# A 1,024-token transformer step on eight cores: queries of the last cross-attention from two products

## The chip, the cores and the metric

The kernel runs on all 8 cores of one Trainium2 chip. Its time is the device time of the slowest core, in microseconds. Three runs of the kernel before took 190.12, 190.78 and 191.88 us (median 190.78). One more execution was recorded by the hardware profiler; it took 189.95 us, with a span of 188.2 us from the first to the last instruction of its slowest core, core 4. All matrices are float32.

## The reference, cut to what matters

Two blocks follow each other on `x` (2 batches, 1,024 tokens, 256 features) with a context of 64 tokens. Block 0 is a cross-attention with adaptive layer norm. Block 1 is:

```python
xn = ada_ln(x, t_emb, ln1_g, ln1_b, aff1_w, aff1_b)
x = x + mha(xn, xn, xn, sa_...)          # self-attention, 16 heads of 16
x = x + mha(x, u, u, ca_...)             # cross-attention on the context u
xn = ada_ln(x, t_emb, ln2_g, ln2_b, aff2_w, aff2_b)
h = jax.nn.gelu(xn @ ffn_w1 + ffn_b1, approximate=False)
x = x + (h @ ffn_w2 + ffn_b2)
```

with `mha`: Q = q_in Wq + bq, K and V alike, softmax(Q K^T / 4) V, and `out @ ow + ob`. The place of the change is between the second and the third line. With attn the normalised output of the self-attention, Wo its output matrix, x1 the rows that enter it, the queries are

Q = (x1 + attn Wo + bo) Wq + bq, which equals (x1 + bo) Wq + attn (Wo Wq) + bq.

## The kernel before, in words

A batch belongs to four cores; each core keeps all 1,024 tokens of its batch for keys and values and owns 256 of them (two tiles of 128, `OB` = 2), for which it computes the result. Features lie in two blocks of 128 (`DB` = 2). Nothing plans the work: each engine's instructions are written out in order, and named semaphores join them. PE is TensorE, DVE VectorE, ACT ScalarE, POOL GpSimd, SP the queue that issues most transfers.

**Self-attention.** The 16 heads go in four groups (`NG`), each in eight steps of 128 keys (`TB`), 32 steps in all. In a step PE makes two tiles of transposed scores (`sa_weights`, L715) into four banks of PSUM, `T_BANKS`; ACT takes exponentials (L1394) into `probs`; every second step PE multiplies two earlier steps' exponentials by the values (`sa_attend`, L725). The maxima of the softmax come from a second set of score tiles (`sa_scores`, L701), which DVE reduces (L1138), one instruction a tile. Their first 24 stand ahead of the loop, the last 40 go two a step through steps 0 to 19. They and the small jobs (turning maxima L708, turning a group's output L734) share a ring of three banks, `J_BANKS`, of which a job waits for the one three before it.

Ahead of the loop, PE makes the last scores of that first set with matmuls of no use between them (`keep_clock`, L573), which write to a bank that nobody reads; DVE ends that stretch with the context's values (L1054), for which PE waits.

**Between the attentions.** After the last step the last group's output is evicted, turned (L734), normalised by DVE (L1157, L1160, the tile `attn`, printed as `w_q`), and turned to features-first (L833); ACT copies it to `aT`, printed as `w_p` (L1403). Half of that, features of the first two groups, was done in the loop: turned at step `EARLY_TURN` = 24 (L807), copied by ACT (L1398), and for the first tile multiplied by Wo at step 28 (L740).
**Cross-attention.** ACT adds the bias and rounds (`qoT` high part, L1412), DVE takes the rest (low part, L1198), PE makes scores from three products of the parts (L860), DVE takes maxima (L1205), PE turns those (L873), ACT copies them (L1418), and PE makes transposed weights (L866), subtracts the maxima by a matmul (L901) and the rest follows: exponentials, sums, values, output projection, layer norm and the FFN (L929, L939).

SP issues in its own order; before the loop it copies keys and queries into stacked tiles `ka` (L283) and `qm` (L303), and waits there for the parts to be ready.

Of the kernel before, what the change touches and what calls it, by code (L numbers as in the profile page):

```python
# [40 lines left out]
EARLY_TURN = 24  # L41
# [26 lines left out]
def build(nc, t, out):  # L68
    with ExitStack() as ctx:
# [65 lines left out]
        attn = w_q0[:]  # L135
        aT = w_p0[:]
        x2T, xh2 = w_kv0[:, 0, :].rearrange("p (d n) -> p d n", d=DB), w_kv0[:, 1, :].rearrange("p (i n) -> p i n", i=OB)
        v_grp = w_ada[:].rearrange("p a k n -> p (a k n)").rearrange("p (t h n) -> p t h n", t=TB, h=H)
# [18 lines left out]
        def bank(c, k):  # L157
# [38 lines left out]
        x2T_full, x2T_ready, cq_full, cq_high, cq_low = (  # L196
            sem("x2T_full"), sem("x2T_ready"), sem("cq_full"), sem("cq_high"), sem("cq_low"))
# [57 lines left out]
        SO_BANKS = (J_BANKS[JOB["out", 1] % len(J_BANKS)], T_BANKS[3])  # L255
# [5 lines left out]
        def _(sp):  # L261
# [46 lines left out]
            queries(1)  # L308
            stack(1, range(2), k_high, k_low)
# [19 lines left out]
        def _(pool):  # L329
# [110 lines left out]
            pool.wait_ge(x2T_full, OB)  # L440
# [8 lines left out]
        def _(pe):  # L449
# [287 lines left out]

            def project_attention(d, i):
# [75 lines left out]
            keep_clock(3, T_BANKS[0])  # L814
# [15 lines left out]
            keep_clock(4, T_BANKS[2])  # L830
            pe.wait_ge(sa_job_taken, len(JOBS))
            for i in range(OB):
                nc.tensor.transpose(ps[:, T_BANKS[i], 0:P], attn[:, i, P:D], ident).then_inc(aT_full, 1)  # L833
            keep_clock(2, T_BANKS[2])
            for i in range(OB):
                if i == 1:
                    project_attention(0, i)
                pe.wait_ge(aT_ready, i + 2)
                project_attention(1, i).then_inc(so_full, 1)
            keep_clock(2, T_BANKS[2])  # L840
# [5 lines left out]
            keep_clock(1, T_BANKS[2])  # L846
            for i in range(OB):
                pe.wait_ge(x2T_ready, i + 1)
                for o in range(DB):
                    for d in range(DB):  # L850
                        last = nc.tensor.matmul(ps[:, 2 * i + o, 0:P], w_ca[:, 0, d, o * P:(o + 1) * P],  # L851
                                                x2T[:, d, i * P:(i + 1) * P], start=(d == 0), stop=(d == DB - 1))
                    last.then_inc(cq_full, 1)
            pe.wait_ge(kbd_high, 2)
            pe.wait_ge(kbd_low, 2)
            for i in range(OB):
                for d in range(DB):
                    pe.wait_ge(cq_low, i * DB + d + 1)
                    for k, (l, r) in enumerate(PRODUCTS):
                        last = nc.tensor.matmul(ps[:, 4 + 2 * i + d, :], qoT[:, l, d, i * P:(i + 1) * P],  # L860
                                                kbd[:, 1, r, d, :], start=(k == 0), stop=(k == len(PRODUCTS) - 1))
                    last.then_inc(cs_full, 1)
            def weights_own(p):

                for n, (l, r) in enumerate(PRODUCTS):
                    nc.tensor.matmul(ps[:, 4 + p // 2, p % 2 * OWN:(p % 2 + 1) * OWN],  # L866
                                     kbd[:, 1, l, p // PB, p % PB * P:(p % PB + 1) * P], qoT[:, r, p // PB, :],
                                     start=(n == 0), stop=False)

            FIRST_WEIGHTS = ((0, 2), (4, 6))  # L870
            for i in range(OB):
                pe.wait_ge(cmax_done, (i + 1) * DB)
                nc.tensor.transpose(ps[0:H, i, 0:P], negmax[:, 0, i, :], ident).then_inc(cmaxT_full, 1)  # L873
                for p in FIRST_WEIGHTS[i]:
                    weights_own(p)
# [18 lines left out]
            pe.wait_ge(vbd_ready, 2)  # L894
            for u in range(NP // 2):
                for p in (2 * u, 2 * u + 1):
# [4 lines left out]
                    last = nc.tensor.matmul(ps[:, 4 + u, p % 2 * OWN:(p % 2 + 1) * OWN], pick[:, p, :], maxT[:, 0, 0:OWN], start=False, stop=True)  # L901
# [43 lines left out]
        def _(dve):  # L945
# [218 lines left out]

            for u in range(EARLIEST):
# [11 lines left out]
            for g in range(NG):  # L1177
                for kb in range(TB):
# [4 lines left out]
                    if kb == TURN_MAX and g + 1 < NG:  # L1183
                        sa_take_maxima(g + 1)
                    if kb == TURN_OUT and g > 0:
                        sa_normalise(g - 1)
            sa_normalise(NG - 1)

            dve.wait_ge(own_biased, 1)
            for i in range(OB):  # L1190
                dve.wait_ge(so_full, i + 1)
                nc.vector.tensor_tensor(x_tok[:, i], ps[:, SO_BANKS[i], 0:D], x_tok[:, i], ALU.add).then_inc(x2_ready, 1)  # L1192

            for i in range(OB):
                for o in range(DB):
# [3 lines left out]
                        out=qoT[:, 1, o, i * P:(i + 1) * P], in0=ps[:, 2 * i + o, 0:P], scalar=vec[:, at:at + 1],  # L1199
                        in1=qoT[:, 0, o, i * P:(i + 1) * P].bitcast(F32), op0=ALU.add,  # L1200
                        op1=ALU.subtract).then_inc(cq_low, 1)
            for i in range(OB):
                for d in range(DB):
                    dve.wait_ge(cs_full, i * DB + d + 1)
                    nc.vector.tensor_reduce(negmax[:, 0, i, d * HB:(d + 1) * HB],  # L1205
                                            ps[:, 4 + 2 * i + d, :].rearrange("p (h k) -> p h k", k=LK),
                                            AX.X, ALU.max, negate=True).then_inc(cmax_done, 1)
            for n, (d, first, last) in enumerate(((0, 0, OB), (1, 0, 1), (1, 1, 2))):
# [51 lines left out]
        def _(act):  # L1260
# [112 lines left out]
            context_keys(1)  # L1373

# [26 lines left out]
            for i in range(OB):  # L1401
                act.wait_ge(aT_full, i + 2)
                nc.scalar.activation(aT[:, 1, i * P:(i + 1) * P], ps[:, T_BANKS[i], 0:P], ACT.Copy).then_inc(aT_ready, 1)  # L1403
            for i in range(OB):
                act.wait_ge(x2T_full, i + 1)
                nc.scalar.activation(x2T[:, :, i * P:(i + 1) * P], ps[:, 4 + i, 0:D].rearrange("p (d n) -> p d n", d=DB),  # L1406
                                     ACT.Copy).then_inc(x2T_ready, 1)
            for i in range(OB):
                for o in range(DB):
                    act.wait_ge(cq_full, i * DB + o + 1)  # L1410
                    at = VCOL["L1_xcond_ca_qb"] + o
                    nc.scalar.activation(qoT[:, 0, o, i * P:(i + 1) * P], ps[:, 2 * i + o, 0:P], ACT.Identity,  # L1412
# [3 lines left out]
            for i in range(OB):  # L1416
                act.wait_ge(cmaxT_full, i + 1)
                nc.scalar.activation(maxT[0:H, 0, i * P:(i + 1) * P], ps[0:H, i, 0:P], ACT.Copy).then_inc(cmaxT_ready, 1)  # L1418
            for u in range(NP // 2):
                act.wait_ge(cst_full, u + 1)  # L1420
                nc.scalar.activation(probs[:, u, :], ps[:, 4 + u, :], ACT.Exp, scale=SCALE).then_inc(cexp_done, 1)
# [73 lines left out]
```

## Time and profile before

| | us |
|---|---|
| runs of the kernel | 190.12, 190.78, 191.88 |
| the profiled execution | 189.95 |
| its span, slowest core (core 4) | 188.2 |
| spans of the eight cores | 185.5 to 188.2 |
| PE busy | 174.3 (93%) |
| DVE busy | 110.7 (59%) |
| ACT busy | 86.0 (46%) |
| POOL busy | 41.4 (22%) |

The last chain of work runs through PE for 79% of the span, through DVE for 11%. PE's busy time includes the matmuls of no use, so it is not all needed. Times below are counted from the span's start. In the chain of waits a row is a start, a length and what fills it; in a timeline a row adds what the engine had waited for.

### The profile page before, as it was taken

The page shows a single profiled execution, that of the slowest core. Times are in us where ns is not written, and L with a number is a line of the kernel's source. Part 1 is how long each engine was busy: PE and PEld are TensorE (multiplying, and loading weights), DVE is VectorE, ACT ScalarE, POOL GpSimd, SP SyncE. Part 2 cuts the span into 40 slices and gives each one's busy share as a digit, 9 for nine tenths or more (in the row PEclk, how much of TensorE's full clock was granted, in tenths as well). Part 3 has the DMA queues.
Part 4 walks back from the last instruction along what each step waited for, and adds up shares of the span by engine and source line. Part 5 has one row for each costly group of instructions (what it writes and reads, how often), then busy time and mean ns, then how long its engine had stood idle before and what let it go on. Part 6 is the DMA issues. An engine that isn't in the chain of part 4 may idle for free.

```text
span 188.2 us, 3091 instructions; the slowest of 8 cores (185.5 to 188.2 us)
## 1 busy us (share of the span) xinstructions
PE 174.3 (93%) x1184; PEld 117.4 (62%) x1184; DVE 110.7 (59%) x257; ACT 86.0 (46%) x178; POOL 41.4 (22%) x53
## 2 busy tenths in 40 slices
PE   6488979999999999999897999999899999999994
PEld 2154566666676785568655556556345578757994
DVE  3634996355344757578987777877610137294690
ACT  5004594704363227422304666747689523441730
POOL 1310669300000202017756010000400191005000
PEclk9958999999999999999997899999999999999999
DMA  5999677994000001668874614000000000000001
GB/s 87 296 276 345 241 170 170 343 220 107 0 0 3 0 2 28 156 155 195 200 168 108 226 25 199 2 4 0 0 4 0 2 5 0 0 0 3 0 0 56
DMA packets 7311, 17.86 MB, mean 95 GB/s; under 512 B 1440, under 2 KB 2048, under 8 KB 6784
## 3 DMA queue, kind: packets, MB, share of 16 engines
q1 hardware_dynamic: 6928, 15.50, 31.2%
q0 software_dynamic: 288, 2.10, 3.2%
q8 instruction: 9, 0.15, 0.3%
q10 hardware_dynamic: 80, 0.07, 0.1%
q14 instruction: 6, 0.05, 0.1%
HBM read 9.48 MB, written 0.26 MB: 52 GB/s over the span
## 4 chain that ended last, share of the span: by engine, by line
PE 79%; DVE 11%; DMA 4%; issue 2%; ACT 1%; SPq 0%; DVEq 0%
PE ps L715 8%; PE ps L701 8%; PE ps L725 8%; PE ps L488 6%; PE ps L500 6%; DMA w_ada<-in_w_ada 4%; PE ps L929 4%; DVE negmax_half L1138 4%; PE ps L556 4%; PE ps L565 4%; PE ps L573 3%; PE ps L939 3%; PE ps L482 2%; PE ps L546 2%; PE ps L529 2%
## 5 line engine op out<-in xcount | busy, mean ns | idle before, releaser
L1138 DVE TENSOR_REDUCE negmax_half<-ps 128x1 f32<-128x512 f32 x64 | 40.2, 682 | 11.7 <-PE ps L701 11.4
L1394 ACT ACTIVATE probs<-ps 128x512 f32<-128x512 f32 x64 | 33.5, 599 | 20.3 <-PE ps L715 20.0
L701 PE MATMUL ps<-ka,qm 96*128 96x512 f32 x64 | 24.7, 454 | 0.9 <-issue 0.4
L715 PE MATMUL ps<-qm,ka 97*128 97x512 f32 x64 | 22.4, 440 | 1.2 <-issue 1.2
L701 PEld LDWEIGHTS ps<-ka,qm 96*128 96x128 f32 x64 | 12.5, 197 | 8.2 <-DVE negmax_half L1138 5.0
L725 PE MATMUL ps<-probs,w_ada 128*32 128x256 f32 x256 | 17.1, 385 | 0.0
L334 POOL TENSOR_TENSOR rstd<-spread,minus_half 128x4 f32<-128x4 f32 (+1 forms) x6 | 5.2, 867 | 54.2 <-DVE spread L982 39.3
L715 PEld LDWEIGHTS ps<-qm,ka 97*128 97x128 f32 x64 | 11.1, 197 | 8.1 <-issue 4.9
L1280 ACT ACTIVATE probs<-ps 128x512 f32<-128x512 f32 x16 | 8.5, 598 | 13.2 <-PE ps L521 13.2
L1000 DVE TENSOR_REDUCE negmax<-ps 128x16 f32<-128x1024 f32 x8 | 9.7, 1224 | 6.4 <-PE ps L500 6.1
L500 PE MATMUL ps<-kbd,qkT 128*128 128x512 f32 x48 | 12.1, 397 | 1.4 <-DVE qkT L992 1.4
L500 PEld LDWEIGHTS ps<-kbd,qkT 128*128 128x128 f32 x48 | 8.7, 188 | 4.4 <-issue 2.7
L573 PE MATMUL ps<-ka,pick 96*128 96x512 f32 x34 | 11.4, 422 | 0.0
L725 PEld LDWEIGHTS ps<-probs,w_ada 128*32 128x32 f32 x256 | 6.7, 109 | 7.4 <-ACT probs L1394 3.0
L1270 ACT ACTIVATE qkT<-ps,small 128x512 fp32r<-128x512 f32 x8 | 5.5, 685 | 12.7 <-PE ps L488 12.7
L1157 DVE RECIPROCAL rec_g<-ps 128x8 f32<-128x8 f32 x4 | 0.8, 208 | 14.5 <-PE ps L734 14.5
L348 POOL TENSOR_TENSOR x_tok<-x_tok,bc 128x512 f32<-128x512 f32 (+1 forms) x5 | 8.5, 1704 | 0.9 <-DVE w_kv L1233 0.5
L1264 ACT ACTIVATE xT<-ps,ada_b,ada_a 128x512 f32<-128x512 f32 x8 | 5.9, 772 | 5.7 <-PE ps L482 5.6
L580 PE MATMUL ps<-xT 128*128 128x512 f32 x8 | 6.8, 977 | 1.4 <-DVE xT L1058 1.4
L565 PE MATMUL ps<-w_sa,xT 128*128 128x256 f32 x32 | 8.2, 382 | 0.0
L439 POOL TENSOR_TENSOR ka<-xh,qkT 128x2048 fp32r<-128x2048 f32 x1 | 4.6, 4584 | 15.4 <-PE ps L725 15.4
L409 POOL TENSOR_TENSOR w_ada<-w_ada,bc 128x256 f32<-128x256 f32 x8 | 5.7, 731 | 10.1 <-ACT w_ada L1291 10.1
(168 smaller groups left out, 307.6 us busy)
## 6 DMA issues: line engine op xcount, KB each, us to landing
ka<-qkT SPq DMA_DIRECT2D x48, 128.0 KB, 2.4
w_ada<-in_w_ada SPq DMA_DIRECT2D x4, 512.0 KB, 8.3
qm<-probs SPq DMA_DIRECT2D x12, 128.0 KB, 2.4
x_tok<-in_x SPq DMA_DIRECT2D x2, 512.0 KB, 8.5
w_sa<-in_w_sa SPq DMA_DIRECT2D x1, 1024.0 KB, 15.3
w_ca<-in_w_ca SPq DMA_DIRECT2D x1, 1024.0 KB, 6.3
xT<-in_w POOLq DMA_DIRECT2D x1, 1024.0 KB, 5.3
xh<-in_w POOLq DMA_DIRECT2D x1, 1024.0 KB, 5.2
```

Source lines behind the costliest of these rows:

```text
L348: nc.gpsimd.tensor_tensor(rows, rows, bc[:, BROAD.index(name)].unsqueeze(1).to_broadcast([P, n, D]), ALU.add).then_inc(done, 1)
L488: last = nc.tensor.matmul(bank(c, 2 + o), w[:, d, o * P:(o + 1) * P], xT[:, d, c * CH:(c + 1) * CH], start=(d == 0), stop=(d == DB - 1))
L500: last = nc.tensor.matmul(bank(c, i % 2 * 2 + d), qkT[:, l, d, at:at + P], kbd[:, 0, r, d, :], start=(k == 0), stop=(k == len(PRODUCTS) - 1))
L565: last = nc.tensor.matmul(ps[:, SA_VALUE_BANKS[c][i // 2], i % 2 * D:(i % 2 + 1) * D], xT[:, d, at:at + P], w_sa[:, 2, d, :], start=(d == ...
L573: nc.tensor.matmul(ps[:, k, :], pick[0:MAX_ROW, 0, :], ka[0:MAX_ROW, 0, 0:CH], start=True, stop=True)
L701: nc.tensor.matmul(job_bank(("scores", u)), qm[0:MAX_ROW, g, hp, s, i * P:(i + 1) * P], ka[0:MAX_ROW, 2 * g + s, h * CH:(h + 1) * CH], sta ...
L715: nc.tensor.matmul(ps[:, T_BANKS[u % len(T_BANKS)], :].rearrange("p (e n) -> p e n", e=2), ka[0:MAX_ROW + 1, 2 * g + s, kb * P:(kb + 1) * ...
L725: last = nc.tensor.matmul(ps[32 * j:32 * j + 32, PV_BANK, 0:OWN], v_grp[:, kb, g * HG + j, :], sa_probs[:, step % 4, j, :], start=(kb == 0 ...
L1000: nc.vector.tensor_reduce(negmax[:, c, i, :], ps[:, k:k + 2, :].rearrange("p d (h k) -> p (d h) k", k=LK), AX.X, ALU.max, negate=True).the ...
L1138: nc.vector.tensor_reduce(negmax_half[:, h, g, n:n + 1], job_bank(("scores", u)), AX.X, ALU.max, negate=True).then_inc(sa_job_taken, 1)
L1280: nc.scalar.activation(probs[:, p, :], ps[:, WEIGHT_BANKS[c][p], :], ACT.Exp, scale=SCALE).then_inc(exp_done[c], 1)
L1394: nc.scalar.activation(to, ps[:, T_BANKS[u % len(T_BANKS)], :], ACT.Exp, scale=SCALE).then_inc(sa_exp_done, 1)
```

## The change

Wo Wq is made ahead of the loop: its transposed left factor `w_soT` comes by a new transfer of 256 KB on SP's queue, into the place of `w_p0`, which is free by then; four matmuls stand between the last score tiles, where matmuls of no use stood; ACT copies the product out of PSUM (`w_joint`, in the first half of `w_kv0`), and PE waits for that copy ahead of the loop. In step 21 a new job turns the own rows x1 + bo (four transposes) and DVE copies them (`x1T`, in the second half). The turn of attn's first half moves from step 24 to 25, and the product behind it from 28 to 29. After the loop the matmuls of no use are gone; the queries are added up in four banks from x1T Wq, aT's first half times w_joint and its second half. The rows x2 are no longer turned; DVE adds them after the maxima of the cross-attention, and PE waits for that before the rest of its weights. Banks change accordingly.

```diff
-EARLY_TURN = 24
+EARLY_TURN = 25
+ROWS_TURN = 21
...
+            if step == ROWS_TURN:
+                JOBS.append(("rows", 0))
...
+            sp.wait_ge(o_full[1], 2)
+            sp.dma_start(w_soT, t["w_soT"]).then_inc(wp_in, 16)
             stack(1, range(2), k_high, k_low)
...
-            pool.wait_ge(x2T_full, OB)
+            pool.wait_ge(x2_ready, OB)
             add_rows("L1_xcond_ca_ob", 0, OB, own_biased)
...
+            def sa_turn_rows():
+                next_job(("rows", 0))
+                pe.wait_ge(own_biased, 1)
+                for d in range(DB):
+                    for i in range(OB):
+                        last = nc.tensor.transpose(job_bank(("rows", 0))[:, d * OWN + i * P:d * OWN + (i + 1) * P],
+                                                   x_tok[:, i, d * P:(d + 1) * P], ident)
+                last.then_inc(sa_job_full, 1)
+
+            def query_part(i, o, w, rows, d, first=False, last=False):
+
+                return nc.tensor.matmul(ps[:, query_bank(i, o), 0:P], w[:, d, o * P:(o + 1) * P],
+                                        rows[:, d, i * P:(i + 1) * P], start=first, stop=last)
...
+            pe.wait_ge(wp_in, 16 * 2)
+            pe.wait_ge(v_taken[1], 1)
             for u in range(FIRST + 1, EARLY):
                 sa_scores(u)
-                if u > FIRST + 3:
+                n = u - FIRST - 1
+                if n < DB * DB:
+                    last = nc.tensor.matmul(ps[:, JOINT_BANK, n // DB * D:(n // DB + 1) * D],
+                                            w_soT[:, n % DB, n // DB * P:(n // DB + 1) * P], w_ca[:, 0, n % DB, :],
+                                            start=(n % DB == 0), stop=(n % DB == DB - 1))
...
+                else:
                     keep_clock(1, T_BANKS[3])
+            pe.wait_ge(joint_ready, 1)
             keep_clock(1, T_BANKS[3])
...
+                    if step == ROWS_TURN:
+                        sa_turn_rows()
...
-            keep_clock(3, T_BANKS[0])
+            pe.wait_ge(sa_job_taken, JOB["rows", 0] + 1)
+            pe.wait_ge(sa_exp_done, 2 * NG * TB)
+            query_rows(0)
             sa_turn_out(NG - 1)
...
-            keep_clock(4, T_BANKS[2])
+            query_rows(1)
...
-            for i in range(OB):
-                pe.wait_ge(x2_ready, i + 1)
-                turn_own(x_tok, i, 4 + i, x2T_full)
...
+                    query_part(i, o, w_joint, aT, 0)
+            for i in range(OB):
                 pe.wait_ge(aT_ready, i + 2)
                 for o in range(DB):
+                    query_part(i, o, w_joint, aT, 1, last=True).then_inc(cq_full, 1)
+            project_attention(1, 0).then_inc(so_full, 1)
...
+            pe.wait_ge(x2_ready, OB)
             for u in range(NP // 2):
...
+            def sa_take_rows():
+                dve.wait_ge(sa_job_full, JOB["rows", 0] + 1)
+                nc.vector.tensor_copy(x1T, job_bank(("rows", 0)).rearrange("p (d n) -> p d n", d=DB)).then_inc(
+                    sa_job_taken, 1)
...
+            act.wait_ge(joint_full, 1)
+            nc.scalar.activation(w_joint, ps[:, JOINT_BANK, :].rearrange("p (k n) -> p k n", k=DB),
+                                 ACT.Copy).then_inc(joint_ready, 1)
```

PE, ahead of the loop, before: the last seven score tiles (`ka,qm`) with matmuls of no use (`ka,pick`).

```order
L475 MATMUL ps<-w_ca,ctxT 128x256 x2
L701 MATMUL ps<-ka,qm 128x512 x4
L573 MATMUL ps<-ka,pick 128x512
L701 MATMUL ps<-ka,qm 128x512
L573 MATMUL ps<-ka,pick 128x512
L701 MATMUL ps<-ka,qm 128x512
L573 MATMUL ps<-ka,pick 128x512
L701 MATMUL ps<-ka,qm 128x512
L573 MATMUL ps<-ka,pick 128x512 x2
```

The same place in the changed kernel (`w_ca,w_p` is the product Wo Wq).

```order
L491 MATMUL ps<-w_ca,ctxT 128x256 x2
L717 MATMUL ps<-ka,qm 128x512
L818 MATMUL ps<-w_ca,w_p 128x256
L717 MATMUL ps<-ka,qm 128x512
L818 MATMUL ps<-w_ca,w_p 128x256
L717 MATMUL ps<-ka,qm 128x512
L818 MATMUL ps<-w_ca,w_p 128x256
L717 MATMUL ps<-ka,qm 128x512
L818 MATMUL ps<-w_ca,w_p 128x256
L717 MATMUL ps<-ka,qm 128x512
L589 MATMUL ps<-ka,pick 128x512
```

A matmul of the product now follows each of the first four tiles; four matmuls of no use are left of five.

PE, from the last values' matmuls (L725) to the first scores of the cross-attention (L860), before.

```order
L725 MATMUL ps<-probs,w_ada 32x256 x8
L573 MATMUL ps<-ka,pick 128x512 x3
L734 MATMUL ps<-small,pv_sb 128x128 x2
L573 MATMUL ps<-ka,pick 128x512 x4
L833 MATMUL ps<-small,w_q 128x128 x2
L573 MATMUL ps<-ka,pick 128x512 x2
L740 MATMUL ps<-w_sa,w_p 128x256 x3
L573 MATMUL ps<-ka,pick 128x512 x2
L820 MATMUL ps<-small,x_tok 128x128 x4
L573 MATMUL ps<-ka,pick 128x512
L851 MATMUL ps<-w_kv,w_ca 128x128 x8
L860 MATMUL ps<-kbd,qoT 128x512 x12
```

The same place in the changed kernel (`w_kv,w_ca` are rows times Wq, `w_p,w_kv` attention times the product).

```order
L741 MATMUL ps<-probs,w_ada 32x256 x8
L765 MATMUL ps<-w_kv,w_ca 128x128 x4
L750 MATMUL ps<-small,pv_sb 128x128 x2
L765 MATMUL ps<-w_kv,w_ca 128x128 x4
L882 MATMUL ps<-small,w_q 128x128 x2
L765 MATMUL ps<-w_p,w_kv 128x128 x8
L775 MATMUL ps<-w_sa,w_p 128x256
L897 MATMUL ps<-kbd,qoT 128x512 x12
L775 MATMUL ps<-w_sa,w_p 128x256 x2
L914 MATMUL ps<-small,negmax 16x128
```

Sixteen matmuls of the queries stand where eight stood, eight of them in the place of matmuls of no use; two of three products with Wo went behind the scores.

## Rows read from the trace of the kernel before

**Rows 1.** Spans and granted TensorE clock of the cores.
```profile
core 1: 187.3 us, clock 1.000
```

**Rows 2.** Chain of waits on core 4, from the loop's end.
```profile
149.53 0.89 PE ps L573 x3
...
150.43 0.22 PE ps L734 x2
...
152.25 1.36 PE ps L740 x6
...
154.80 2.02 PE ps L851 x16
156.83 2.76 PE ps L860 x12
...
159.70 0.71 PE ps L866 x6
...
161.37 0.12 PE ps L901
```

**Rows 3.** Timeline of core 4, same stretch: ACT and DVE.
```profile
151.72 0.45 ACT L1403 ACTIVATE w_p<-ps 128x128 f32<-128x128 f32 x2 [1.73 <-PE ps L833]
...
152.85 0.42 DVE L1192 TENSOR_TENSOR x_tok<-ps,x_tok 128x256 f32<-128x256 f32 x1 [1.57 <-PE ps L740]
...
155.53 1.71 ACT L1412 ACTIVATE qoT<-ps,small 128x128 fp32r<-128x128 f32 x4 [0.53 <-PE ps L851]
155.93 1.69 DVE L1198 SCALAR_TENSOR_TENSOR qoT<-ps,small,qoT 128x128 fp32r<-128x128 f32 x4 [1.85 <-ACT qoT L1412]
...
157.56 2.76 DVE L1205 TENSOR_REDUCE negmax<-ps 128x8 f32<-128x512 f32 x4
```

**Rows 4.** Chain of waits on core 4, steps 22 to 25 of the loop.
```profile
136.27 1.12 PE ps L715 x4
...
138.39 0.38 PE ps L734 x2
...
139.88 0.47 PE ps L715 x2
```

**Rows 5.** Timeline of core 4, exponentials of steps 26 to 29.
```profile
141.87 4.19 ACT L1394 ACTIVATE probs<-ps 128x512 f32<-128x512 f32 x8
```

**Rows 6.** Timeline of core 4, DVE ahead of the loop.
```profile
95.34 4.28 DVE L1138 TENSOR_REDUCE negmax_half<-ps 128x1 f32<-128x512 f32 x7 [0.76 <-PE ps L701]
```

**Rows 7.** Timeline of core 4, SP issuing key and query copies.
```profile
80.37 1.86 SPq L303 DMA_DIRECT2D qm<-probs  x3
...
83.63 3.86 SPq L283 DMA_DIRECT2D ka<-qkT  x6
```

**Rows 8.** Busy time, granted clock, DMA share and GB/s of a stretch.
```profile
83.50:84.75 1.25, 1.25 (x9) 1.05 (x7) 1.11 (x2) 0.59 (x2) 0.58 (x1) 1.00 0.01 0
```

**Rows 9.** DMA issues: KB of each, and us to landing.
```profile
ka<-qkT SPq DMA_DIRECT2D x48, 128.0 KB, 2.4
...
w_q<-in_w_q SPq DMA_DIRECT2D x1, 256.0 KB, 8.0
```

**Rows 10.** Timeline of core 4: PE's weight load waiting for a key copy.
```profile
87.32 0.19 PEld L701 LDWEIGHTS ps<-ka,qm 96*128 96x128 f32 x1 [0.23 <-DMA ka<-qkT]
```

**Rows 11.** Chain of core 4: idle ahead of the loop, first values.
```profile
98.86 1.20 issue
...
105.55 1.00 PE ps L725 x16
```

**Rows 12.** The same places in the chain of core 1.
```profile
98.87 1.20 issue
100.07 0.70 PE ps L715 x2
...
104.67 1.00 PE ps L725 x16
```

**Rows 13.** Core 4 early in the loop: busy time and granted clock (PEclk).
```profile
102.00:104.00 2.00, 2.00 (x7) 1.51 (x6) 1.59 (x3) 1.38 (x4) 1.23 (x2) 0.50 0.17 29
```

More of the change, by code:

```diff
@@ L252, in job_bank, with query_bank @@
             return ps[:, J_BANKS[JOB[job] % len(J_BANKS)], :]
-        SO_BANKS = (J_BANKS[JOB["out", 1] % len(J_BANKS)], T_BANKS[3])
+        JOINT_BANK = SA_VALUE_BANKS[1][0]
+        SO_BANKS = tuple(J_BANKS[JOB["out", g] % len(J_BANKS)] for g in (1, NG - 1))
+        FREE_BANKS = (J_BANKS[JOB["out", 2] % len(J_BANKS)], PV_BANK)
+        def query_bank(i, o):
+            return T_BANKS[2 * i + o]
+        OWN_SCORE_BANKS = (FREE_BANKS, T_BANKS[0:2])
+        OWN_WEIGHT_BANKS = T_BANKS[2:4] + T_BANKS[0:2]
         OWN_PV_BANKS, OWN_SUM_BANKS = (2, 0), (3, 1)
@@ L736, in sa_turn_out, with query_rows @@
                 last.then_inc(sa_job_full, 1)
+            def sa_turn_rows():
[9 more added lines that the diff above has]
+                                        rows[:, d, i * P:(i + 1) * P], start=first, stop=last)
+            def query_rows(i):
+                for o in range(DB):
+                    for d in range(DB):
+                        query_part(i, o, w_ca[:, 0], x1T, d, first=(d == 0))
             def project_attention(d, i):
@@ L859, in _ @@
                     for k, (l, r) in enumerate(PRODUCTS):
-                        last = nc.tensor.matmul(ps[:, 4 + 2 * i + d, :], qoT[:, l, d, i * P:(i + 1) * P],
+                        last = nc.tensor.matmul(ps[:, OWN_SCORE_BANKS[i][d], :], qoT[:, l, d, i * P:(i + 1) * P],
                                                 kbd[:, 1, r, d, :], start=(k == 0), stop=(k == len(PRODUCTS) - 1))
                     last.then_inc(cs_full, 1)
+            for d in range(DB):
+                last = project_attention(d, 1)
+            last.then_inc(so_full, 1)
             def weights_own(p):
                 for n, (l, r) in enumerate(PRODUCTS):
-                    nc.tensor.matmul(ps[:, 4 + p // 2, p % 2 * OWN:(p % 2 + 1) * OWN],
+                    nc.tensor.matmul(ps[:, OWN_WEIGHT_BANKS[p // 2], p % 2 * OWN:(p % 2 + 1) * OWN],
                                      kbd[:, 1, l, p // PB, p % PB * P:(p % PB + 1) * P], qoT[:, r, p // PB, :],
@@ L900, in _ @@
                         pe.wait_ge(cmaxT_ready, OB)
-                    last = nc.tensor.matmul(ps[:, 4 + u, p % 2 * OWN:(p % 2 + 1) * OWN], pick[:, p, :], maxT[:, 0, 0:OWN], start=False, stop=True)
+                    last = nc.tensor.matmul(ps[:, OWN_WEIGHT_BANKS[u], p % 2 * OWN:(p % 2 + 1) * OWN], pick[:, p, :], maxT[:, 0, 0:OWN], start=False, stop=True)
                 last.then_inc(cst_full, 1)
@@ L1187, in _ @@
             sa_normalise(NG - 1)
[L1189 to L1192, printed above, removed]
             for i in range(OB):
@@ L1205, in _ @@
                     nc.vector.tensor_reduce(negmax[:, 0, i, d * HB:(d + 1) * HB],
-                                            ps[:, 4 + 2 * i + d, :].rearrange("p (h k) -> p h k", k=LK),
+                                            ps[:, OWN_SCORE_BANKS[i][d], :].rearrange("p (h k) -> p h k", k=LK),
                                             AX.X, ALU.max, negate=True).then_inc(cmax_done, 1)
+            dve.wait_ge(own_biased, 1)
+            for i in range(OB):
+                dve.wait_ge(so_full, i + 1)
+                nc.vector.tensor_tensor(x_tok[:, i], ps[:, SO_BANKS[i], 0:D], x_tok[:, i], ALU.add).then_inc(x2_ready, 1)
             for n, (d, first, last) in enumerate(((0, 0, OB), (1, 0, 1), (1, 1, 2))):
@@ L1402, in _ @@
                 act.wait_ge(aT_full, i + 2)
[L1403 to L1407, printed above, removed]
+                nc.scalar.activation(aT[:, 1, i * P:(i + 1) * P], ps[:, FREE_BANKS[i], 0:P], ACT.Copy).then_inc(aT_ready, 1)
             for i in range(OB):
@@ L1411, in _ @@
                     at = VCOL["L1_xcond_ca_qb"] + o
-                    nc.scalar.activation(qoT[:, 0, o, i * P:(i + 1) * P], ps[:, 2 * i + o, 0:P], ACT.Identity,
+                    nc.scalar.activation(qoT[:, 0, o, i * P:(i + 1) * P], ps[:, query_bank(i, o), 0:P], ACT.Identity,
                                          bias=vec[:, at:at + 1]).then_inc(cq_high, 1)
```

35 lines of the change are left out of this document (16 added, 19 removed).

## The prediction

> **What bounds the kernel now.** I read the chain of waits first, since it says whose work sets the end in each stretch, then the timelines beside it for the slack of the others. Between the loop and the cross-attention the chain is PE's row by row [rows 2], but much of that is not work: the three matmuls L573 at 149.53 fill a wait for the eviction and turn of the last group. What really sets the pace there is a relay, PE to ACT or DVE and back: turn, copy, project, add, turn, copy, project, from 149.53 to the first scores at 156.83. From there 2.76 us of scores, then maxima, and at 161.37 the first matmul with them (L901). Everything behind L901 is not touched, so I measure the tail from 149.53 to 161.37, which is **11.84 us** now. In the last third of the loop PE has no gaps (4 tiles 1.12 us [rows 4], 16 value passes 1.00 us [rows 11]) and ACT is nearly full (8 exponentials in 4.19 us, 2.10 a pair of steps against PE's 2.12 [rows 4, 5]). Ahead of the loop DVE is the bound: seven maxima in 4.28 us, 0.61 each [rows 6], while PE idles 1.20 us before its first tile [rows 11].
>
> **The tail, after the loop.** Prices from [rows 2]: a pass of the queries is 2.02 / 16 = 0.126 us, so four matmuls (eight passes) are 1.01; two turns are 0.22; a projection of 256 columns is 2 x 1.36 / 6 = 0.45; the scores 2.76; six weight passes 0.71. In the new order PE does rows times Wq for one tile 1.01, the output's turn 0.22, the other tile 1.01, the turn of attn's second half 0.22, first half times the product 1.01, second half 1.01, one projection 0.45, scores 2.76, two projections 0.91, and then turn 0.11, weights 0.71, turn 0.11, weights 0.71. Sum 10.24 us, against 11.84: **1.60 us less**, if PE never waits. I check each wait against 149.53:
> - The last turn of attn ends at 152.00; ACT's two copies take 0.45 [rows 3] and start about 0.2 behind PE, so they are done near 152.5. PE wants them at 153.01. Slack 0.5: the first half's matmuls are the cover, and without them the wait would show.
> - The first query tile is complete at 153.26. Before, four passes from 154.80 ended at 155.30 and ACT began at 155.53, DVE at 155.93 [rows 3], so ACT now begins at 153.49 and DVE at 153.89, and the first low part (1.69 / 4 = 0.42) is there at 154.31. PE reaches the scores at 154.47. Slack 0.16, the thinnest; if the cover went, 0.2 us would show.
> - The last low part ends at 155.58, the fourth score group starts at 156.54. DVE's four maxima (0.69 each) end near 158.3. PE wants the last two at 158.95, behind the two projections. Before, it waited for them.
> - DVE adds the rows after that, two of 0.42 [rows 3], done near 159.2. PE's new wait for them is at 159.77. Behind this wait stand all the remaining weights, and behind those ACT's exponentials; 0.6 us of slack.
> - ACT's second copy of turned maxima (16 x 128; it cannot take longer than one of 128 x 128, 0.22 [rows 3], by much) follows the turn at 159.06 and ends near 159.6; PE wants it at about 159.9.
> POOL's addition of the output bias moves behind the rows too; only the sum after the output projection waits for it, several us later, so nothing.
>
> A rule against this: the Trainium skill, "TensorE: Matmul & The Clock Gate", section "Back-to-back issue gap", gives about 81 ns a matmul for streams of 128 columns. The row has 126 ns a pass here, and the row decides. By the page's figure, as an estimate, the 32 query passes would be 2.6 us and not 4.0, and the tail would be set by the relay and not by PE.
>
> **The loop.** Four transposes of the rows at step 21 cost PE two times 0.22 [rows 2], and since PE has no gap they lie on the path: +0.44. DVE's copy hides, as DVE has no maxima left from step 20. Moving the turn of attn from step 24 to 25 takes away a wait: from 138.39 to 140.35 PE needs 1.96 us for turn, two tiles, turn and two tiles, because the second turn waits for DVE [rows 4]. Without it, turn and four tiles are 0.38 + 0.94 = 1.32, and two transposes placed behind the values add about 0.21: saved 0.43. The projection only changes place. ACT gets no work, but it starts its exponentials 0.4 later and has then 12 x 0.52 us and two copies before PE's last weights; I count +0.1 for a wait there. Bounds: 0 and +0.5 (nothing given back by the turn). Net for the loop **+0.1**.
>
> **Ahead of the loop.** Four matmuls of two passes, 0.45 each by the projection's price, go between score tiles, and one matmul of 0.23 goes. A tile and a product take 0.23 + 0.45 = 0.68 where DVE takes 0.61 a maximum [rows 6]. So for four tiles PE is the slower, 4 x 0.07 = 0.3; the first tile is issued when it is now, and the last three go at DVE's pace again. I take **+0.2** (bounds 0 and +0.6), since the 1.36 us behind the projection's price hold a short wait for ACT. The copy of the product (one ACT copy) ends over 1 us before the loop begins, while PE would idle anyway [rows 11].
>
> **The new transfer.** SP issues it after 82.23, when the queries' copies are out, and would idle until 83.63 [rows 7]. One issue there is 3.86 / 6 = 0.64, so it fits. On the wire it is 256 KB, against 128 KB per key copy [rows 9]; key copies go one per 0.64, hence 200 KB/us and 1.3 us for it. From 83.50 to 84.75 nothing was moved [rows 8]. So it fits in that gap just about; 0 on the path, bounds 0 and +1.3, the latter because a key copy gates PE at 87.32 [rows 10] and DVE behind it.
>
> **Sum.** -1.60 + 0.1 + 0.2 = **-1.3 us**. Against the profiled execution's 189.95 (span 188.2) that is 188.65; the median of the runs is 0.83 above it. The two middle values of the four known times (190.12, 190.78) average 190.4, so I say **189.1**.
>
> **Rivals.**
> 1. **The half clock at the loop's start goes away.** On core 4 the granted clock was 0.50 (1.2 GHz) from 102 to 104 [rows 13], after a stretch of waits on DVE and 1.20 us of idling; first tiles to first values took 105.55 - 100.06 = 5.49 us. Core 1 had the same idle time and the clock 1.000 all through [rows 1], and took 104.67 - 100.07 = 4.60 [rows 12]. So the dip is 0.9 us, and core 1's span, 187.3, is 0.9 less than core 4's. The products make PE busier just before, which speaks for it; that the idle 1.2 us stays, and that PE still waits for DVE's maxima before it, speaks against. Time: 189.1 - 0.9 = 188.2. The Trainium skill's page "TensorE: Matmul & The Clock Gate", section "What's actually happening", ties the two clock levels to how busy the engine has been of late; by that rule the fuller stretch should help, and the trace agrees in that the dips follow PE's sparsest stretch. Chance 0.25.
> 2. **The gain is eaten in the loop and ahead of it.** The rows' job at +0.5, the products at +0.6, and two of the thin slacks in the tail at 0.2 each: 0.4 + 0.4 + 0.4 = 1.2 more than counted, a gain of 0.1 left: 190.3. Against it: each price above is from the same kind of row. Chance 0.13.
> 3. **The transfer is late and holds up the keys.** If it lands as w_q did, 8.0 us after its issue [rows 9], it occupies the DMA engines until about 90.2 and not 84.8, and the key copies behind it are up to 5.4 late; PE waits at 87.32 already [rows 10], so all of it shows: 189.1 + 5.4 = 194.5. It decides from 1.3 us of lateness, a landing over 3.8 us after the issue; below that the kernel is not slower. For it: the new transfer stands ahead of these copies in the same queue. Against: w_q's row is from the crowded start, and the wire is empty here. Chance 0.06.
> 4. **The half clock comes earlier and falls on the products**, doubling eight passes: +1.8, so 190.9. In no core of this trace is it that early. Chance 0.03.
>
> **Numbers.** The forecast has the remaining 0.53; its own spread is 188.4 to 190.0. The range 187.5 to 191.0 takes in rivals 1, 2 and 4, the bounds of the products, and the spread of single runs (190.12 to 191.88 before). A measurement of this kernel can tell about 1% from no change, 1.9 us. Faster by over that: rival 1 (-2.2) and a small part of the forecast, 0.28. Slower: rival 3 and little else, 0.08. Within it: 0.64.
>
> **What would show it.** In the profile of the changed kernel: the first scores' row about 5.0 us after the last values' end (7.3 before); no wait of PE on ACT's copies of attn or on the low parts; DVE's adds finished before PE's row with the maxima; four transposes of x_tok at step 21 and no gap before the turn of attn; the first tile of the loop 0.2 later; GB/s above zero in the gap near 84 and no later key copy. The prediction is wrong if PE waits anywhere in the new tail for over 0.3 us, if PE is idle behind the weight transfer, or if the loop lengthens by over 0.5.

## The result, and the profile after

The changed kernel took 187.73, 187.77, 187.88 and 187.90 us, median **187.82**, against a median of 190.46 for the kernel before (four runs, 190.12 to 191.88). The ratio is 0.987, with a 95% interval of 0.983 to 0.991. Executions in which the cores of one die ran at a much lower clock and took over 205 us, as two of 26 of the kernel before did beside e0, are left out here and below. Its profiled execution took 187.88 us, with a span of 186.1. The forecast was 189.1 with a range of 187.5 to 191.0: the direction and the range held, the gain, 2.64 us, was twice the likeliest case's 1.3. 188.2, the time given for rival 1, is the closest of those written down.

Three stages of the chain account for it. The slowest core is core 7 here. First the stretch ahead of the loop and its start, answering [rows 6, 11, 12]:

```profile
93.83 0.22 DVE negmax_g L1186
...
95.32 0.23 PE ps L717
95.55 0.43 PE ps L818 x2
...
99.14 0.45 PE ps L589 x2
99.59 0.99 issue
100.58 0.70 PE ps L731 x2
...
105.18 1.00 PE ps L741 x16
```

Tile and product now alternate without a gap, 0.23 and 0.43 us. PE idles 0.99 us where it idled 1.20. From the start of its first tile (100.58) to the first values (105.18) it takes **4.60 us**, where core 4 before took 5.50. The row of busy time over the same window as [rows 13] has the granted clock in the third column from the right:

```profile
102.00:104.00 2.00, 2.00 (x8) 1.15 (x8) 2.00 (x5) 2.00 (x5) 1.77 (x2) 1.00 0.00 0
```

1.00 instead of 0.50, and so on all eight cores. Before, six of the eight cores fell to half clock at this place; they took 5.5 to 5.6 us from first tile to first values, the other two 4.6.

The loop's last third, answering [rows 4]:

```profile
135.94 0.59 PE ps L759 x4
136.53 0.93 PE ps L731 x4
137.46 1.00 PE ps L741 x16
138.46 0.37 PE ps L750 x2
138.83 0.91 PE ps L731 x4
139.73 1.00 PE ps L741 x16
140.73 0.37 PE ps L854 x2
...
143.04 1.29 PE ps L731 x4
```

The four transposes of the rows (L759) are there, and so is what pays for them: no gap between the output's turn (138.46) and the next values (139.73), 1.27 us where 1.96 were needed; the second turn (L854) now stands behind these values. First values to the loop's end is 44.07 us against 43.98 (on all cores 44.04 to 44.09 against 43.98 to 44.05).

The tail, answering [rows 2], and the timeline of ACT, DVE and the scores' matmuls beside it, answering [rows 3]:

```profile
149.25 1.09 PE ps L765 x8
150.34 0.22 PE ps L750 x2
150.56 0.89 PE ps L765 x8
151.45 0.23 PE ps L882 x2
151.68 1.79 PE ps L765 x16
153.47 0.43 PE ps L775 x2
153.91 2.82 PE ps L897 x12
156.72 0.86 PE ps L775 x4
157.58 0.11 PE ps L914
157.69 0.71 PE ps L907 x6
...
159.23 0.12 PE ps L943
```
```profile
152.84 1.14 ACT L1459 ACTIVATE qoT<-ps,small 128x128 fp32r<-128x128 f32 x4 [0.78 <-PE ps L765]
153.24 1.12 DVE L1242 SCALAR_TENSOR_TENSOR qoT<-ps,small,qoT 128x128 fp32r<-128x128 f32 x4 [2.05 <-ACT qoT L1459]
...
153.74 2.98 PE L897 MATMUL ps<-kbd,qoT 128*128 128x512 f32 x12
...
154.71 2.74 DVE L1249 TENSOR_REDUCE negmax<-ps 128x8 f32<-128x512 f32 x4 [0.34 <-PE ps L897]
...
157.37 0.74 DVE L1255 TENSOR_TENSOR x_tok<-ps,x_tok 128x256 f32<-128x256 f32 x2
```

PE stands in every row from 149.25 to 159.23 with no wait between: **9.98 us**, against 11.84. (The timeline has the scores from 153.74, where their first matmul starts; the chain has them from 153.91, where the matmul before them ends, as matmuls overlap.) The last maxima end at 157.45 and the additions at 158.11, ahead of PE's use of either. From L943 to the end it is 26.87 us (186.1 - 159.23), before 26.83.

From DVE's joined maxima (L1144 before, L1186 now) to the tail's end the slowest cores went 161.37 - 93.58 = 67.79 and 159.23 - 93.83 = 65.40: **-2.39 us**, of which -1.86 tail, +0.09 loop, -0.90 start of the loop, +0.28 ahead of it. The two cores that had no half clock before gained 1.5 us in these stages.

### The profile page after: what moved, and what is told of

The parts are those of the page before. It is cut to its first block, busy times and chain, and to the rows that moved or that the text cites. A ratio compares the mean times of both kernels' runs of the same rounds, so it can differ in the third digit from the quotient of the medians.

```text
span 186.1 us, 3117 instructions; the slowest of 8 cores (183.2 to 186.1 us)
## 1 busy us (share of the span) xinstructions
PE 173.9 (93%) x1195; PEld 117.9 (63%) x1195; DVE 110.9 (60%) x258; ACT 85.3 (46%) x177; POOL 41.5 (22%) x53
## 4 chain that ended last, share of the span: by engine, by line
PE 80%; DVE 10%; DMA 4%; issue 2%; ACT 1%; SPq 0%; DVEq 0%
PE ps L741 8%; PE ps L731 8%; PE ps L717 8%; PE ps L504 6%; PE ps L516 6%; DMA w_ada<-in_w_ada 4%; PE ps L971 4%; PE ps L572 4%; PE ps L581 4%; DVE negmax_half L1180 4%; PE ps L981 3%; PE ps L498 2%; PE ps L562 2%; PE ps L545 2%; PE ps L765 2%
## 5 line engine op out<-in xcount | busy, mean ns | idle before, releaser
L731 PE MATMUL ps<-qm,ka 97*128 97x512 f32 x64 | 21.2, 424 | 1.0 <-issue 1.0
L717 PEld LDWEIGHTS ps<-ka,qm 96*128 96x128 f32 x64 | 12.0, 188 | 7.5 <-DVE negmax_half L1180 4.6
L596 PE MATMUL ps<-xT 128*128 128x512 f32 x8 | 7.8, 1101 | 1.4 <-DVE xT L1100 1.4
L971 PE MATMUL ps<-w_kv,xT 128*128 128x128 f32 x64 | 7.6, 277 | 0.0
```

The lines of the kernel that those rows point to most:

```text
L717: nc.tensor.matmul(job_bank(("scores", u)), qm[0:MAX_ROW, g, hp, s, i * P:(i + 1) * P], ka[0:MAX_ROW, 2 * g + s, h * CH:(h + 1) * CH], sta ...
L731: nc.tensor.matmul(ps[:, T_BANKS[u % len(T_BANKS)], :].rearrange("p (e n) -> p e n", e=2), ka[0:MAX_ROW + 1, 2 * g + s, kb * P:(kb + 1) * ...
L971: last = nc.tensor.matmul(ps[:, 2 * i + f // 4, f % 4 * P:(f % 4 + 1) * P], w_1[:, d, f * P:(f + 1) * P], x2T[:, d, i * P:(i + 1) * P], st ...
```

## The experiments

The theory after the result: the tail is shorter because PE no longer waits there, and the half clock went because of what the change does to PE ahead of the loop. The second part was tested most, since the forecast gave it a chance of 0.25 only. Where a stage length is given, it is the same on all cores within 0.06 us unless a spread is given.

**e0, the change itself**, run with the next three on one chip.

> The changed kernel once more, beside the three below on one chip. Its theory: tail 1.9 us shorter (149.25 to 159.23 instead of 149.53 to 161.37), loop +0.1, start of the loop +0.3, and the half clock at the loop's start gone, 0.9 us. That sums to -2.6 us, ratio 0.986. If the missing half clock was chance, the granted clock falls again at the loop's start on most cores and the ratio is about 0.991.

Measured: ratio 0.989 (0.986 to 0.992), 187.80 against 190.12 us. No core fell: first tile to first values 4.60 to 4.62, tail 9.96 to 9.99. So the missing half clock was not chance of one profile. The mean clocks of the timed executions say the same. Core 4 of the kernel before has 0.973, with the fall at the loop's start and an earlier one near 9 to 16 us; a core of the change with that earlier fall alone has 0.982. In the 24 executions of the kernel before on this chip 40 of 192 cores have 0.973; in e0 no core of 48 is below 0.98.

**e1, the tail alone.** The product is not made; what is loaded in its place is the transposed Wo, into the product's place, and its transfer waits for four more semaphores of that place (left out below, as is ACT's copy).

```diff
-            sp.dma_start(w_soT, t["w_soT"]).then_inc(wp_in, 16)
+            sp.dma_start(w_joint, t["w_soT"]).then_inc(wp_in, 16)
...
             for u in range(FIRST + 1, EARLY):
                 sa_scores(u)
-                n = u - FIRST - 1
-                if n < DB * DB:
-                    last = nc.tensor.matmul(ps[:, JOINT_BANK, n // DB * D:(n // DB + 1) * D],
...
+                if u > FIRST + 3:
                     keep_clock(1, T_BANKS[3])
-            pe.wait_ge(joint_ready, 1)
             keep_clock(1, T_BANKS[3])
...
```

> The change without the product ahead of the loop: what is loaded as the product is the transposed Wo, so the queries are other numbers; scores and fillers ahead of the loop stand as before. Theory (the products are what keeps the clock up): the half clock is back on most cores, loop start 0.3 earlier than in the change, ratio 0.991 (-1.8 us). Rival (the clock stayed up by chance, or because of something later): no half clock, ratio 0.985 (-2.9 us), faster than the change itself.

Measured: ratio 0.9925 (0.989 to 0.996). The tail is 9.96 to 9.98, as in the change; six of eight cores fall to half clock again, and idle is 1.21 us. In its nine timed executions 18 of 72 cores have a mean clock of 0.973 or less. Busy time and clock of its slowest core (columns as in the row of the change above):

```profile
101.00:103.00 2.00, 2.00 (x6) 1.57 (x5) 1.68 (x3) 1.61 (x4) 2.00 (x3) 0.50 0.17 39
```

So the tail's gain is the tail's own, and the clock depends on the stretch ahead of the loop. The ratio is a little short of the 0.991 expected, within its interval.

**e2, the product alone**, with its transfer, its copy by ACT and PE's wait for that copy, in the kernel before; nothing reads it.

```diff
+            sp.wait_ge(o_full[1], 2)
+            sp.dma_start(w_soT, t["w_soT"]).then_inc(wp_in, 16)
...
             for u in range(FIRST + 1, EARLY):
                 sa_scores(u)
-                if u > FIRST + 3:
+                n = u - FIRST - 1
+                if n < DB * DB:
+                    last = nc.tensor.matmul(ps[:, JOINT_BANK, n // DB * D:(n // DB + 1) * D],
...
+                else:
                     keep_clock(1, T_BANKS[3])
...
```

> The kernel before, plus the transfer of transposed Wo, the four matmuls of the product and its copy, whose result nothing reads; the rest as before. Theory: +0.3 us at the loop's start and -0.9 us because the half clock is gone on all cores: ratio 0.997 (-0.6 us). Rival: half clock still there, ratio 1.0015 (+0.3 us).

Measured: no core falls, idle 0.99, 4.60 to 4.61 us from first tile to first values, tail still 11.82 to 11.84. The ratio is 0.9989 (0.997 to 1.001), short of the 0.997 expected and not clear of no change. The stage did what the theory says; the time did not follow in full. The time is that of the slowest core. The cores reach the loop at different times (97.0 to 101.3 us in this profile, 97.2 to 100.1 before), and a core that is late there and had no half clock anyway gains nothing and loses 0.3. Core 1 before was such a core. The mean clocks fit this: in 19 of the 24 executions of the kernel before the slowest core has 0.973, in the 12 of e2 it has 0.982 seven times and 1.000 five times. Part of the lateness goes with the earlier fall: in the fourteen profiles together 23 of 112 cores were at half clock from about 8 to 15 us, and they start the joined maxima at 93.4 us on average, the other 89 at 91.9. No run tests that.

**e3, fillers instead of products.**

```diff
             for u in range(FIRST + 1, EARLY):
                 sa_scores(u)
-                if u > FIRST + 3:
-                    keep_clock(1, T_BANKS[3])
+                keep_clock(2 if u <= FIRST + 4 else 1, T_BANKS[3])
```

> The kernel before with more matmuls of no use between the last seven score tiles: two after each of the first four, one after each of the others, and no product, transfer or copy. Theory (it is how busy TensorE is ahead of the loop, not what it computes): the half clock is gone, loop start +0.2, ratio 0.996 (-0.7 us). Rival (it is the product's own kind of matmul, or the shorter idle time): half clock stays, ratio 1.001.

Measured: no core falls, idle 1.00; ratio 0.9994 (0.997 to 1.002), again less than the stage would give and not clear of no change. In the 12 timed executions each of e2 and e3 no core of 96 has a mean clock below 0.98. It is not the kind of matmul. But e2 and e3 both filled the gaps between tiles and shortened the idle time at the end, so two more kernels part these.

**e8, shorter idle, gaps as before.**

```diff
             for u in range(FIRST + 1, EARLY):
                 sa_scores(u)
                 if u > FIRST + 3:
                     keep_clock(1, T_BANKS[3])
-            keep_clock(1, T_BANKS[3])
+            keep_clock(2, T_BANKS[3])
```

> The kernel before with one more matmul of no use at the very end ahead of the loop: idle 0.97 us there instead of 1.20, the gaps between the score tiles as before. If the shorter idle time is what took the half clock away in the change, no core shows it; if it is the fuller stretch between the score tiles, most cores still show it. Time within 0.5% of the kernel before.

Its slowest core:

```profile
98.32 0.70 PE ps L573 x3
99.02 0.97 issue
99.99 0.70 PE ps L715 x2
...
104.59 1.00 PE ps L725 x16
```

No core falls, with one matmul of 0.23 us added and nothing else. Its single execution took 189.06 us.

**e9, gaps filled, longer idle.**

```diff
             for u in range(FIRST + 1, EARLY):
                 sa_scores(u)
-                if u > FIRST + 3:
-                    keep_clock(1, T_BANKS[3])
-            keep_clock(1, T_BANKS[3])
+                keep_clock(2 if u <= FIRST + 4 else 1 if u < EARLY - 1 else 0, T_BANKS[3])
```

> The kernel before with two matmuls of no use behind each of the first four score tiles and one less at the end: idle 1.23 us, gaps between the tiles filled. If the fuller stretch took the half clock away, no core shows it; if the shorter idle time did, most cores show it. Time within 0.5% of the kernel before.

The edit left out two fillers at the end and not one, so the idle time was 1.45 us and not 1.23. Core 5, one of four that fell:

```profile
98.22 0.23 PE ps L701
98.45 1.45 issue
99.90 0.81 PE ps L715 x2
100.71 0.85 PE ps L701 x2
...
105.52 1.00 PE ps L725 x16
```
```profile
101.00:103.00 2.00, 2.00 (x6) 1.58 (x5) 1.41 (x3) 1.54 (x4) 2.00 (x3) 0.50 0.02 5
```

Before the idle time PE has no gap at all from 94.57 on, a fuller stretch than in e8, and still half of the cores fall. Its single execution took 191.72 us. With 1.45 us this run does not tell whether filled gaps would have kept the clock up at the old 1.20.

**e7, the change without its fillers.**

```diff
-                else:
-                    keep_clock(1, T_BANKS[3])
             pe.wait_ge(joint_ready, 1)
-            keep_clock(1, T_BANKS[3])
```

> The change without its four matmuls of no use ahead of the loop; the four products stay. If it is the idle time just before the loop that brings the half clock, it grows to about 1.4 us and the clock falls on about half of the cores or more, and those need 5.5 us instead of 4.6 from the first tile to the first values. If the products by themselves keep the clock, no core falls.

Measured: idle is 1.85 us and not 1.4, and five of eight cores fall, three of them with 5.6 us from first tile to first values and two with 7.0 and 7.1. The slowest:

```profile
101.27 1.13 PE L731 MATMUL ps<-qm,ka 97*128 97x512 f32 x2 [1.85 <-DVE vtx L1093]
```

Taken together, one profiled execution of each kernel, by the idle time of PE just before the loop:

| kernel | idle, us | gaps between the last tiles | cores at half clock |
|---|---|---|---|
| before | 1.20 | open | 6 of 8 |
| e1 | 1.21 | open | 6 of 8 |
| e9 | 1.45 | filled | 4 of 8 |
| e7 | 1.85 | filled, then open | 5 of 8 |
| e8 | 0.97 | open | 0 of 8 |
| change, e0, e2, e4, e10 | 0.99 | filled | 0 of 40 |
| e3 | 1.00 | filled | 0 of 8 |
| e5, e6, e11 | none | filled, open, filled | 0 of 24 |

The idle time at the end goes with the clock, whether the gaps before it are filled or open. The product makes PE 0.2 us later at the end of that stretch, and e8 shows that this alone is enough. That more work in the stretch keeps the clock up is not borne out: from the first of the last seven tiles to the loop e9 has 17 matmuls in 5.67 us and e8 13 in 5.33. What is left open is whether the last wait counts or all of PE's idle time in that stretch, which is 0.99 us in the change, 1.29 in e8, 1.45 in e9 and 1.53 before and so parts the kernels as well. Why the clock stays up in e8 is not settled by these runs.

**e4, the turn of attn back at step 24.** `EARLY_TURN = 24`, nothing else.

> The change with the turn of attn's first half back at step 24 and its product at step 28. Theory (moving it hid a wait for VectorE, which pays for the rows' four transposes): first values to loop's end 44.4 to 44.5 us instead of 44.07, the wait between the two turns back in the chain. Rival (the transposes of the rows had slack anyway): still 44.1.

Measured: first values to the loop's end 44.39 to 44.44 us instead of 44.07. Chain of its slowest core:

```profile
138.68 0.38 PE ps L750 x2
139.06 0.02 issue
139.09 0.22 DVE rec_g L1199
...
139.33 0.37 DVE w_q L1202 x2
139.70 0.04 issue
139.74 0.44 PE ps L854 x2
```

The wait for DVE is back, and the loop is 0.34 longer. The forecast had 0.43 for that wait, less 0.1 for one on ACT that comes in its place, and 0.44 for the transposes it pays for. Against the kernel before, e4 has the transposes without what pays for them, and its loop is about 0.4 longer. Its single execution took 188.47 us, which by itself shows nothing of 0.34.

**e10, the cover of the low parts taken away.** PE's work is the same, one projection stands behind the scores instead of ahead of them.

```diff
-            project_attention(1, 0).then_inc(so_full, 1)
             pe.wait_ge(kbd_high, 2)
...
+            project_attention(1, 0).then_inc(so_full, 1)
             for d in range(DB):
                 last = project_attention(d, 1)
```

> The change with the one projection ahead of the cross-attention's scores moved behind them, so that it no longer covers the rounding of the query parts. TensorE's work is the same. Theory: TensorE reaches the scores 0.43 us earlier and waits for the low parts there, so the tail of 9.98 us grows by 0.1 to 0.3. Rival (VectorE's maxima set this stretch, not TensorE): they start earlier and the tail shrinks by 0.2 to 0.3.

Measured: the tail is 10.39 to 10.43 us, 0.43 more; I had expected 0.1 to 0.3. Timeline of core 0:

```profile
152.88 1.13 DVE L1242 SCALAR_TENSOR_TENSOR qoT<-ps,small,qoT 128x128 fp32r<-128x128 f32 x4 [2.05 <-ACT qoT L1459]
...
153.38 2.97 PE L896 MATMUL ps<-kbd,qoT 128*128 128x512 f32 x12 [0.27 <-DVE qoT L1242]
```

PE waits for the first low part, and what is lost is the whole price of the projection, 0.43. The scores come no earlier without it: their first matmul starts 4.49 us behind the loop's end (148.89 here) and their row takes 2.97 us, in the change it is 4.49 us behind (149.25) and 2.98. In both kernels it starts 0.50 us behind the start of the first low part. So in the change the projection and the low part are ready together, with nothing to spare. The theory holds in kind: in the change PE has work all through this tail, and where its cover goes the relay through ACT and DVE comes back at once. But at the first scores the relay is level with PE. Its single execution took 187.89 us; one is too few to show 0.43.

**e5, what was left ahead of the loop.** The idle time there is a wait for DVE's addition of the context's values (L1054 before), which stood behind seven maxima though its input was ready before them.

```diff
+            sa_scores(FIRST + 1)
             pe.wait_ge(v_taken[0], 2)
             context_values(1)
...
             for u in range(FIRST + 1, EARLY):
-                sa_scores(u)
+                if u > FIRST + 1:
+                    sa_scores(u)
...
-            for u in range(FIRST + 1, EARLY):
-                sa_maximum(u)
+            sa_maximum(FIRST + 1)
             context_values(1)
+            for u in range(FIRST + 2, EARLY):
+                sa_maximum(u)
```

> The change, and in it one score tile moved ahead of the matmuls of the context's values, and VectorE's addition that ends them moved from behind the last maximum ahead of the loop to behind the first of the seven. Theory (what is left ahead of the loop is TensorE waiting 0.99 us for that addition): TensorE goes into the loop 0.9 to 1.0 us earlier, the half clock stays away, ratio 0.983. Rival (the transfer of the turned maxima or VectorE's own work is the next wait): start of the loop only 0.3 earlier or less, or the time comes back in the first steps, ratio 0.987.

Measured: ratio **0.980** (0.976 to 0.984), 186.79 us. Chain of its slowest core:

```profile
94.12 0.22 DVE negmax_g L1188
...
99.43 0.45 PE ps L589 x2
99.89 0.47 PE ps L731 x2
...
104.25 1.00 PE ps L741 x16
```

No idle time is left; from the joined maxima to the first values it is 10.13 us, where the change took 11.35 and the kernel before 11.97. No core falls.

**e6, the same in the kernel before.**

> The same two moves in the kernel before, whose matmuls of no use are as they were. If the idle time just before the loop is what brings the half clock, it goes with that idle time: 1.2 + 0.9 us less per core, ratio 0.990. If it is how full the stretch before is, the clock may still fall on most cores, as that stretch is as thin as before: about 1.1 us less, ratio 0.994.

Measured: ratio 0.988 (0.983 to 0.992), 188.26 us, no core falls, tail 11.81 to 11.84 as before. Its gaps between tiles are the open ones, and with no idle time before the loop the clock stays up. With two moved statements it gains what the whole change gained.

**e11, e5 without its fillers.** The same edit as in e7, in e5.

> The fastest so far (context's values taken early) without the four matmuls of no use ahead of the loop, which fill no wait any more. Theory (VectorE's maxima now set the pace there): TensorE enters the loop up to 0.9 us earlier and loses most of it to waits for maxima in the first steps; 0.2 to 0.4 us less at the first values, ratio 0.979. Rival (TensorE sets it): 0.9 us less, ratio 0.976. In neither does the clock fall, as TensorE idles nowhere for long.

Measured: 4.85 us from first tile to first values instead of 4.37, but 9.86 instead of 10.13 us from the joined maxima to the first values, so these come 0.27 earlier, as the theory said. No core falls. The ratio is 0.990 (0.983 to 0.997), where 0.979 was expected. The interval is wide, and its slowest core in the profile reached the loop at 100.8 us, against 99.9 in e5. So neither a gain nor a loss of the whole time is shown; e5 remains the fastest kernel measured.

## Why the prediction was right, and where it was not

**Tail.** Right in kind: the relay gone, no wait of PE between its rows. The size was short, 1.86 against 1.60. The step that failed is the price of a query pass, 2.02 / 16 = 0.126 us. In the kernel before the row of 16 passes starts behind a wait for ACT's copy, as PE's weight loads show:

```profile
154.78 1.86 PEld L851 LDWEIGHTS ps<-w_kv,w_ca 128*128 128x128 f32 x16 [0.29 <-ACT w_kv L1406]
```

Its first two passes start 0.21 us apart and all later ones 0.112, also where one tile follows the other. In the change 16 passes right behind other work are 1.79 us, 0.112 each. The 32 passes took 1.09 + 0.89 + 1.79 = 3.77 us and not 4.04, which is the whole difference; the first of these rows has such a start too. The parts for ACT and DVE were priced too high in the same way: 1.14 and 1.12 us for four, where [rows 3] have 1.71 and 1.69, because before they came at PE's pace. The thinnest slack, 0.16 for the first low part, was not there: e10 shows none. The forecast let PE go on at the end of that part, but the part takes 0.35 us and the scores' first matmul starts 0.15 behind its end. That the tail still shows no wait there is in part luck.

**The rule weighed there.** The Trainium skill, "TensorE: Matmul & The Clock Gate", section "Back-to-back issue gap", has about 81 ns a matmul for 128 columns. Measured is 112 ns a float32 pass, loads of weights included. The trace lies between the page and my price. By the page's figure, as an estimate, the relay would have set the tail. PE had no wait in it, but e10 has the relay level with PE at the first scores, so that case was nearer than my slack of 0.16 said.

**Loop.** +0.09 against +0.1. e4 shows that both halves are real: about 0.4 for the transposes, 0.34 given back by the turn. That is 0.43 less a wait for ACT, forecast at 0.1: the four tiles at 143.04 take 1.29 us, where four without a wait take 1.12 [rows 4].

**Ahead of the loop.** +0.28 against +0.2. Tile and product alternate at 0.66 us where DVE takes 0.61, as reckoned.

**The transfer.** It cost nothing. SP issues it at once behind the queries' copies, and the wire that was empty then carries it, answering [rows 7, 8]:

```profile
82.42 0.57 SPq L324 DMA_DIRECT2D w_p<-in_w_soT  x1
83.88 3.81 SPq L297 DMA_DIRECT2D ka<-qkT  x6
```
```profile
83.75:85.00 1.25, 1.25 (x9) 1.06 (x7) 1.11 (x2) 0.59 (x2) 0.58 (x1) 1.00 0.73 195
```

PE's wait for the first key copy of the second half is 0.25 us, before 0.23 [rows 10]. Rival 3 falls.

**The half clock.** This is the step that missed in the likeliest case: I left it as it was and gave its going 0.25. The argument against it was that the idle time stays. It did not stay the same, it went from 1.20 to 0.99 us. The forecast's own numbers pointed there: with 0.68 us for a tile and a product against 0.61 for a maximum, PE is delayed by more than DVE, and its wait for DVE gets shorter. The argument for it, a fuller stretch, is not needed, as e8 left the stretch open and no core fell, and it is not enough, as e9 filled it and four cores fell behind 1.45 us of idle time. So where the measured time lies near rival 1's 188.2, its number came out by a path that was not the one argued. The Trainium skill's "What's actually happening" on the same page ties the clock to how busy the engine has been of late; by that rule the clock keeps up where PE works more, and e8, with one matmul more and the clock at 1.00, agrees with it. e9, with more matmuls than e8, still fell on four cores, so the amount of work alone does not order these runs.

**From stages to the time.** The stages sum to -2.39 us on the slowest cores, the medians differ by 2.64 (2.32 in e0), the two profiled executions by 2.07. In these the slowest core starts the joined maxima at 93.58 and 93.83 us, 0.25 later after the change; over the fourteen profiles that start lies between 92.9 and 95.9. That such differences also make up the rest of the medians' is likely but not shown. Rivals 2 and 4 did not occur.

## What to carry to other kernels

Before a duration is used as a price, look whether its group holds a wait or starts behind one: instructions that follow another engine's pace look slower than they are. A reassociation that turns a relay between engines into one engine's work pays if that engine has fillers or gaps in its place, and one independent matmul ahead of each hand-over is the cover to keep. Where an engine waits at the head of a loop, look for an instruction that stands late in the other engine's order though its input is ready; here moving one such addition and one score tile was worth as much as the whole change.

## What the runs showed of the hardware

PE at the loop's start fell to 1.2 GHz (granted clock 0.50) on 21 of 32 cores in the profiles of the four kernels with 1.20 to 1.85 us of idle time just before, and on none of 56 in the seven with 0.97 to 1.00 us, among them one that differed from the kernel before by a single matmul of 0.23 us. Nor did it on the 24 cores of the three with no idle time there. Once down it cost 0.9 to 1.0 us, and 2.4 on two cores of e7. A gain of 0.9 us on six cores of eight, with 0.3 lost on all, made only 0.3 us between the medians, not clear of no change (e2); in e2's profile the slowest core is the one that reached the loop last, at 101.3 us and without any fall. A matmul pass of 128 columns with its weight load took 0.112 us in a stream and 0.21 at a start behind a wait, and from the end of DVE's part to the matmul that reads it there were 0.15 us.
